# Row scores in two PSUM banks and column scores in three, in the attention of a three-stage transformer kernel

## The edit

The first two banks, 0 and 1, hold row scores, and banks 2, 3 and 4 hold column scores. Column unit n takes bank `SBK[n % 3]`, and TensorE waits before it for the exponential of unit n-3 in place of n-2. Through the length of `SA`, row unit n now waits for the maximum of unit n-2 in place of n-3. Nothing is added to or taken from the work of any engine.

```diff
-    SBK, O, MISC_A, MISC_B = (3, 4), 5, 6, 7
-    SA = (0, 1, 2)
+    SBK, O, MISC_A, MISC_B = (2, 3, 4), 5, 6, 7
+    SA = (0, 1)
...
-            if not first(n, 2):
-                wait(pe, exp_done, n - 1)
+            if not first(n, len(SBK)):
+                wait(pe, exp_done, n - len(SBK) + 1)
         r, at = divmod(h, HH)
-        mm = pe.matmul(ps[:, SBK[h % 2], kc * S:(kc + 1) * S], half(ka[sl], r)[:, at, kc * P:(kc + 1) * P],
+        mm = pe.matmul(ps[:, SBK[n % len(SBK)], kc * S:(kc + 1) * S], half(ka[sl], r)[:, at, kc * P:(kc + 1) * P],
...
-        nc.scalar.activation(pt[:, g % 2, j, :], ps[:, SBK[h % 2], :], ACT.Exp, scale=SCALE).then_inc(exp_done, 1)
+        nc.scalar.activation(pt[:, g % 2, j, :], ps[:, SBK[(NH * b + h) % len(SBK)], :], ACT.Exp, scale=SCALE).then_inc(exp_done, 1)
```

## The program it belongs to

```python
x = x + 0.5 * _L0_ffn_ref(_layernorm(x), ...)      # mixture of 8 experts, top 2
x = x + _L0_attn_ref(_layernorm(x), ...)           # the stage that is changed
x = x + 0.5 * _L0_ffn_ref(_layernorm(x), ...)

def _L0_attn_ref(x, Wq, Wk, Wv, Wo, bo):           # x: 16 x 256 x 128, 16 heads of 4
    left = x[..., :E // 2]
    q, k, v = (left @ W.T for W in (Wq, Wk, Wv))   # each reshaped to (N, S, H, Dh)
    energy = jnp.einsum('nqhd,nkhd->nqkh', q, k)
    att = jax.nn.softmax(energy / scale, axis=2)
    out = jnp.einsum('nqkh,nkhd->nqhd', att, v)
    return out.reshape(N, S, E // 2) @ Wo.T + bo
```

## Where the time went without the edit

| what | value |
|---|---|
| median of 3 runs | 642.99 us |
| profiled execution | 641.71 us, span 639.9 us |
| busy over the span | PE 84%, DVE 65%, ACT 57%, POOL 58% |
| maximum of the row scores (DVE, x256) | 165.9 us busy, 682 ns each |
| exponential of the column scores (ACT, x256) | 145.9 us busy, 593 ns each |

### One profiled run, no edit

The page is one execution under the profiler, slowest core; times in us unless marked ns, Lnnn a source line. Parts: engine busy times, 40 slices in busy tenths (PEclk is TensorE's granted clock), DMA queues, the critical chain, the costliest instruction groups (busy, mean ns, idle before and its releaser), DMA issues.

```text
span 639.9 us, 14478 instructions
## 1 busy us (share of the span) xinstructions
PE 539.0 (84%) x4465; PEld 370.5 (58%) x4465; DVE 414.3 (65%) x1578; ACT 367.6 (57%) x867; POOL 374.1 (58%) x458
## 2 busy tenths in 40 slices
PE   3439999899998878989898989898986999999940
PEld 2338888799896333334343434343335888989930
DVE  6947656423334978889898989898614744444526
ACT  2105554455653158887878787877772556656520
POOL 3778755870140866666788886634324677766640
PEclk9999999999999569999999999999996999999985
DMA  8877537585453333222323332221030575555429
GB/s 272 263 233 238 184 122 253 167 269 178 158 170 94 80 83 103 78 72 72 89 81 95 86 92 69 81 72 33 19 117 27 167 235 191 177 168 178 158 77 354
DMA packets 69546, 90.47 MB, mean 141 GB/s; under 512 B 11712, under 2 KB 49568, under 8 KB 69472
## 3 DMA queue, kind: packets, MB, share of 16 engines
q1 hardware_dynamic: 55360, 67.09, 33.8%
q0 software_dynamic: 8640, 17.97, 9.2%
q10 hardware_dynamic: 5472, 4.49, 2.2%
HBM read 35.13 MB, written 31.74 MB: 104 GB/s over the span
## 4 chain that ended last, share of the span: by engine, by line
PE 47%; POOL 16%; DVE 13%; issue 11%; ACT 5%; DMA 4%; SPq 3%; POOLq 0%; ACTq 0%; DVEq 0%
PE ps L722 21%; PE ps L736 10%; DVE attn_nm L1357 6%; POOL x_rows L468 5%; PE ps L1072 3%; POOL attn_yg L1265 3%; PE ps L1041 3%; PE ps L711 2%; POOL route_rstd L300 2%; ACT attn_pt L1175 2%; DMA experts_x<-x_rows 1%; PE ps L737 1%; PE ps L1112 1%; POOL y_tokens L829 1%; DMA second_y<-y_tokens 1%
## 5 line engine op out<-in xcount | busy, mean ns | idle before, releaser
L1357 DVE TENSOR_REDUCE attn_nm<-ps 128x2 f32<-128x512 f32 x256 | 165.9, 682 | 20.7 <-PE ps L1057 18.3
L793 DVE SCALAR_TENSOR_TENSOR experts_act<-ps,route_cols,experts_silu 128x256 f32<-128x256 f32 x170 | 81.0, 483 | 134.9 <-ACT experts_silu L757 134.5
L1175 ACT ACTIVATE attn_pt<-ps 128x512 f32<-128x512 f32 x256 | 145.9, 593 | 38.7 <-PE ps L1041 37.5
L722 PE MATMUL ps<-experts_xT,experts_w 128*128 128x256 f32 x680 | 167.6, 390 | 0.0
L468 POOL DMA_INDIRECT x_rows<-route_xn,route_rows x128 | 126.5, 988 | 67.9 <-issue 35.8
L722 PEld LDWEIGHTS ps<-experts_xT,experts_w 128*128 128x128 f32 x680 | 124.4, 193 | 14.6
L757 ACT ACTIVATE experts_silu<-ps,route_cols 128x256 f32<-128x256 f32 x170 | 80.4, 474 | 73.4 <-PE ps L722 71.4
L1041 PE MATMUL ps<-attn_qa,attn_ka 64*128 64x256 bf16 x512 | 97.5, 278 | 14.2 <-ACT attn_pt L1175 13.8
L1057 PE MATMUL ps<-attn_ka,attn_qa 64*128 64x256 bf16 x512 | 99.4, 290 | 9.7 <-DVE attn_nm L1357 6.4
L736 PE MATMUL ps<-w_table,experts_act 128*128 x680 | 99.6, 282 | 1.0 <-ACT experts_y_tokens L769 0.7
L829 POOL DMA_INDIRECT y_tokens<-experts_y_tokens,experts_to x78 | 74.7, 957 | 36.8 <-ACT experts_y_tokens L774 20.7
(11 more groups left out here) (173 smaller groups left out, 668.3 us busy)
## 6 DMA issues: line engine op xcount, KB each, us to landing
experts_w<-w_table SPq DMA_DIRECT2D x85, 256.0 KB, 2.9
experts_x<-x_rows SPq DMA_DIRECT2D x85, 132.0 KB, 2.2
y_rows<-experts_y_tokens SPq DMA_DIRECT2D x46, 128.0 KB, 1.8
attn_qa<-kq_pieces SPq DMA_DIRECT2D x32, 156.0 KB
attn_ka<-kq_pieces SPq DMA_DIRECT2D x32, 144.0 KB
x_rows<-no_rows SPq DMA_DIRECT2D x24, 132.0 KB
kq_pieces<-attn_kqp SPq DMA_DIRECT2D x32, 96.0 KB
x_rows<-route_xn,route_rows POOLq DMA_INDIRECT x128
```

The lines of the kernel that those rows point to most:

```text
L722: mm = pe.matmul(ps[:, q % 2 * 2 + k, w * SLOTS:(w + 1) * SLOTS], m["w"][:, q % WR, at + k * P:at + (k + 1) * P], m["xT"][:, q % 2], start ...
L793: nc.vector.scalar_tensor_tensor(out=m["act"][:, q % 2, k], in0=ps[:, q % 2 * 2 + k, SLOTS:2 * SLOTS], scalar=route["col"](part, at, CH + ...
L1175: nc.scalar.activation(pt[:, g % 2, j, :], ps[:, SBK[h % 2], :], ACT.Exp, scale=SCALE).then_inc(exp_done, 1)
L1357: nc.vector.tensor_reduce(nm[:, qc, 2 * pair:2 * pair + 2], ps[:, SA[(UR * b + k) % len(SA)], :].rearrange("p (j t) -> p j t", t=S), AX.X, ...
```

## Expected

No engine had much room; VectorE's waits counted. Loss of 0.7 to 1.4 us a step, less half of about 1.0, over 16 steps, GpSimd pacing about a third: likeliest +4 us, so 647 us, range 639 to 655.

## Timing with the edit

New time over old: 1.0234, so slower.

The kernel after takes 657.92 us, the median of 4 runs (656.31 to 659.28), against 642.57 us before (641.93 to 643.85). The ratio is 1.0234, 95% interval 1.0217 to 1.0252: 15 us slower. The profiled span went from 639.9 to 655.3 us.

What follows compares the result with a forecast made beforehand.

Steps and rivals of the forecast that it cites:

- The direction: Whole kernel: slower, likeliest +4 us; chance 0.53 of slower by over 0.3%.
- gross loss: Attention: two to four of eight groups of products with V falling badly cost a step 0.7 to 1.4 us.
- The holes: VectorE idle up to 0.36 us where PE is inside a group of products with V as it should refill.
- the 0.42 us that I read as the refill: With score banks full, time from the next row unit's first matmul to the next maximum's start: 0.42 us.
- a refill and a burst of products: Row unit behind a group of products with V: 0.42 + 0.62 = 1.04 us, against one 0.68 us maximum.
- the credit: VectorE's wait for PE in attention, about 1.0 us a step: half should go, PE no longer held by exponentials.
- The longest wait in the list: PE's weight loads waited 47.8 us for exponentials, against 7.2 us for maxima; most of the first would go.
- with GpSimd setting the pace in about a third: Of 16 attention steps, about a third paced by GpSimd; there small changes in other engines may not show.

## Afterwards

### Why the prediction was wrong

**The main cause.** The kernel lost 15 us because TensorE may run only two row units ahead of VectorE in place of three. TensorE issues in order and has other work between the row units: eight products with V (0.62 us), transposes, projections, routing. If it is held until an earlier maximum is done, makes the unit that waited for it, and then meets such a burst, VectorE has one unit in hand and the one just made, 2 x 0.60 = 1.20 us of work. In the grown step that was traced, 1.60 us passed from the end of the maximum that released TensorE (329.74 us) to the start of the maximum behind the burst (331.34 us), so VectorE ran dry for 0.41 us. Three units last 1.80 us and cover it. With three row banks kept and only the wait tightened in front of such bursts, the kernel took 656.57 us, close to the 657.92 us of the change; with it tightened at the four units of a step that have no burst behind them, 643.01 us, the time of the kernel before, though TensorE was held there too. At full clock the loss is 0.69 us in a step without routing and between 0 and 1.55 us in a step with it. Over the attention stage it makes 10.4 of its 13.8 us of growth; this is the stage's growth less the 3.4 us that the clock took, below.

**The direction and the mechanism were right.** I forecast slower, by holes in VectorE behind bursts of TensorE. I put the gross loss at 0.7 to 1.4 us a step; steps at full clock grew by 0 to 1.55 us. The holes I estimated at up to 0.36 us each; the first one in a grown step was 0.41 us. That these lie so close is in part luck. I set one unit, 0.68 us, against a refill and a burst of products, 1.04 us; in the trace it is two units of 0.60 us each (four maxima in a row took 2.47 us) against 1.60 us. And the 0.42 us that I read as the refill, from the matmul at 330.23 us to the maximum at 330.65, was none: that maximum read a unit made at 328.14 us, and VectorE had been at other work just before. The refill itself, where VectorE did wait, took 0.46 us in the median of 33 cases in the trace of before.

**The step that failed** was the credit, "half of which should go as PE is no longer held by exponentials". I took 0.5 us a step off the loss for the third column bank. TensorE's waits for exponentials did halve, from 61.9 to 29.9 us, but VectorE got nothing from it: with the third column bank taken away again the kernel took 659.27 us, within the intervals the same as with it (657.92 us), and its steps at full clock had the same length. The credit is 0 here. The reason that fits the traces is that ScalarE was not the reader that was behind. In the trace of before, the exponential of a column unit ended before the maximum of the row unit issued with it in 196 of 224 pairs (batches 2 to 15), and after the change ScalarE's idle time before exponentials grew from 38.7 to 52.5 us though it had been given the bank. The longest wait in the list was that of an engine held by a reader that was not behind. A third column bank beside three row banks was not run, so this is shown for two row banks alone.

**A second step failed**: "with GpSimd setting the pace in about a third", for which I took a third off the loss. GpSimd did set the pace of batches 8 to 11 before: in batches 8 and 9 it was busy 27.4 of 32.40 us and otherwise stood still only between and for the issue of its instructions. But it had no time to give. After, the two batches took 33.88 us at the same busy time, and its new idle time was a wait of 1.11 us for ScalarE and one of 0.35 us for VectorE, together what the two batches grew by. The loss fell unevenly, 1.55 us on batch 8 and none on batch 9, but the batches with routing (5 to 13) grew by 0.70 us at full clock on average (17.25 us taken for batch 6), as much as the 0.69 us of batches 3 and 4 without it. Whether GpSimd's pace hid some of the holes in batches 9 and 11 was not tried.

**A term was missing**: the clock. After, the granted clock fell to 1.2 GHz for parts of three stretches in attention where it had stayed at 2.4 GHz before. Two steps with such a stretch took 1.4 us each more than the same step at full clock in a kernel with the same lead (18.61 against 17.25 us with three row banks used with a lead of two, and 17.56 against 16.13 us with two and two banks), and the exponentials of the last batch but one 0.6 us more (14.61 against 13.98 us before), 3.4 us together. My gross 0.7 to 1.4 us a step over 16 steps is 11 to 22 us; the 10.4 us that are the lead's lie just under it, the clock brings them to 13.8 us, and the expert stages add the rest. The credit and the third together had made +4 us of it.

### What to carry to other kernels

Buffers between an in-order producer and a reader are sized by what the producer does between two refills: the number of buffers times the reader's pace (here two or three times 0.60 us) has to cover the time from the release of the producer to the next unit behind the longest burst (here 1.60 us). Give the spare buffer to the reader that is behind. A long wait of the producer for some reader did not show here which that is; the order in which the two readers finished the same unit did. And new short waits of TensorE can cost twice, once in the step and once in the clock: here 10.4 and 3.4 us.

### What the runs showed of the hardware that I had not expected

Less work for TensorE made the kernel slower. With three quarters of one half of the product with V left out, the undisturbed steps were shorter (13.52 against 14.33 us), and yet the kernel took 646.09 us against 642.47 us, because the granted clock from 240 to 490 us was 0.91 in place of 0.98. It was lower in every run: the mean clock of the whole kernel was 0.910 to 0.937 in ten runs, and 0.949 to 0.954 in thirteen of the kernel before. TensorE was busy 218.34 of 250 us in that stretch in the kernel before, and 215.29 us, stretched by the lower clock, in the kernel with less work.

The clock also fell more often after the change, where TensorE waited more for maxima, although no single wait for a maximum there, from 240 to 490 us, was longer than 1.3 us. The Trainium skill, "TensorE: Matmul & The Clock Gate", section "A second HAM failure mode: psum-queue depth-cycling", tells of a kernel that cycles through PSUM banks, idles for short times between groups of matmuls, and so swings between the two clock levels. The traces here agree in part: there are three low stretches between 240 and 480 us after the change, with short waits of TensorE all through, but none before, where it cycles through banks too. Nor does the clock follow the length of the waits: from 240 to 490 us weight loads waited 36.9 us for maxima in the kernel after and 24.9 us in the one with three row banks and a lead of two, whose clock fell more. Two kernels with equal steps at full clock (two row and two column banks, and three row banks used with a lead of two) still differed by 4.6 us, 659.27 against 663.86 us, with mean clocks of 0.940 and 0.928 in their profiles. What sets how often the clock falls for one schedule was not tried.
